# A transformer layer with 32 experts on one core: slot map by one-hot matrices, attention written out on two rings of PSUM banks, expert rows weighted before they are summed

## The chip, the core and the metric

The kernel runs on one core of a Trainium2 chip. Five engines work beside each other, each through its own instruction queue, in order: TensorE (PE in the profile, its weight loads are PEld), VectorE (DVE), ScalarE (ACT), GpSimd (POOL), and SyncE (SP), which here only issues DMAs. They wait for each other by semaphores. The metric is the device time of one execution in microseconds; lower is better.

## The reference

x has 2048 tokens of 256 values. All is float32.

```
xn  = layernorm(x)
# attention: 16 heads of 16, rotary angles, causal
q, k, v = split(xn @ Wqkv.T);  q, k = rope(q), rope(k)
att = softmax(mask(q @ k.T / 4)) @ v @ Wout.T
# gate: 32 experts in 8 groups, the best 4 groups, of them the best 6 experts
s   = sigmoid(xn @ gate_w.T);  w = 2.5 * s[picked] / sum(s[picked])
y   = sum over picked e of w_e * ((silu(xn @ w11[e].T) * (xn @ w33[e].T)) @ w22[e].T)
sh  = (silu(xn @ sw1.T) * (xn @ sw3.T)) @ sw2.T
out = x + att + y + sh
```

## The kernel before

All engines run one program each, in these stages.

**Projections and routing** (16 tiles of 128 tokens). PE turns a normalized tile (`turn_row`), multiplies it with all projection weights (`proj`, L989), and multiplies the shared expert's hidden values (`shared_down`, L1005). DVE normalizes (`norm`, L679, two tiles ahead of the tile in work), rotates q and k (`rope`, L690 to L699), forms the shared expert's hidden values, and adds its result (`shared_add`, L715). After every fourth tile DVE routes those four (`route`, L744 to L779): it picks six experts for each token and leaves their weights in `wgt`. The product of L1005 for tile t waits until tile t-1's result was added.

**Slot map.** Every picked (token, expert) pair gets a slot; an expert owns whole tiles of 128 slots, 128 tiles in all. DVE works out each pair's slot (L803 to L844). POOL then writes each token's number to its slot in DRAM by 96 indirect DMAs (L494); SP reads that list back as `tok_i`.

**Attention.** Heads go in four groups of four. q and k are written as six bf16 terms per value side by side (`prepare`, on POOL, L460 to L467), then turned by PE. Queries go in four chunks of 512; a chunk c has 4(c+1) key blocks of 128, so a group has 40 and the whole 160. For each key block PE makes four heads' scores (`st`, L1106, mask L1109), ACT takes the exponentials (L605), and PE multiplies with the values one block later (`pv`, L1121). The scores need the row maxima beforehand: `mx` strips, 80 for a group (L1081, mask L1084), each two heads by up to 512 keys, which DVE reduces (L875); `mc` splits the maxima in three terms (L886 to L895); `mt` turns them into three extra rows of the queries (L970, L900). At a chunk's end ACT copies the sums (`oe`), PE turns them (`ot`) and DVE divides (L918, L920).

The order is written out beforehand by `weave`: between the score steps of one group it spreads strips and turns of the next, evenly by count. The parts are `opening` and `first` (24 blocks), `body` (40 blocks: the last chunk of a group, then three chunks of the next), run twice in a hardware loop, then after the experts once more, and `last_part` (16 blocks). Each part ends by running dry (`flush`). `Place` counts semaphores for all of it, with loop registers where needed.

PSUM has eight banks. Strips alternate between banks 0+1 and 2+3, scores between 4 and 5, values are in 6, and 7 takes maxima, output transposes and some turns. First-half turns of the next group use 0 and 1. Turned q and k are kept twice, for even and odd groups. Copies of turned q and k are ACT's but for the four `kv` of a group, which are DVE's (L880).

**Experts**, after two bodies. For each of the 128 slot tiles POOL gathers 128 normalized rows from DRAM (L506, eight buffers, released by PE's turn of the tile seven before the newest), PE turns them (L970) and makes gate and up (L1202), ACT and DVE make the gated hidden values (L622, L940, L943), PE turns these and multiplies down (L1215), ACT copies the result (L524) and stores four tiles at a time. SP loads each expert's weights into one of eight buffers when that buffer's expert is through. PE reads the owner of a tile from `owner_row` into a register. From the second eight tiles on, PE, ACT and DVE run in hardware loops of 8, 8 and 4 tiles; in PE's loop the owners of the three tiles before are read anew at its start.

**Combine.** DVE works out six weights for each token (`weigh`, L848 to L852, six times). For each token tile POOL gathers its six result rows (L515, two buffers), and DVE adds them with their weights (`combine`, six instructions at L861), eight tiles within the third body, eight within `last_part`. The output projection (`oT`, `oM`, L1146, added at L913) of the first twelve tiles is spread over `last_part`; the last four follow.

## Time and profile before

| | |
|---|---|
| three runs | 1077.21, 1072.3, 1079.48 us, median 1077.21 |
| the profiled execution | 1078.25 us, its span 1076.5 us |
| PE busy | 912.9 us (85%), mean granted clock 0.924 of full |
| DVE busy | 681.7 us (63%) |
| ACT busy | 522.8 us (49%) |
| POOL busy | 402.6 us (37%) |
| chain that ended last | PE 65%, DVE 16%, issue 6%, ACT 5%, DMA 2%, POOL 2% |

The span goes from the first to the last instruction that the profile shows. The stages lie at 0 to 142 us (projections, routing), 142 to 162 (counts and first turns), 162 to 280 (`first`), 280 to 431 and 431 to 579 (`body` twice), 579 to 819 (experts), 819 to 1002 (`body`), 1002 to 1064 (`last_part`'s blocks), and the last projections to 1076.5. Matmuls overlap in the profile, so busy PE is not PE at its peak. An idle time in brackets stands for the engine just before the instruction, with what released it.

### The profile page before, as it was taken

To read this page: it belongs to the slowest core of one execution; us is meant where nothing else is said; L and a number is where in the kernel's file an instruction comes from. 1 tells how busy PE (TensorE), PEld (TensorE's weight loads), DVE (VectorE), ACT (ScalarE), POOL (GpSimd) and SP (SyncE) were. 2 spreads that over 40 slices of the span, in tenths; PEclk is the share of its full clock that TensorE was granted. 3 is DMA by queue.
4 is the path that set the end of the run, shared out by engine and by line. 5 is a ranking of instruction groups with operands and counts; after the bars stand their busy time and mean duration, and the time that the engine had idled before them with its cause. 6 is when DMAs were issued, how large, how long until landed. Compare 5 with 4: busy or idle time off the path is not lost.

```text
span 1076.5 us, 18808 instructions
## 1 busy us (share of the span) xinstructions
PE 912.9 (85%) x5505; PEld 484.0 (45%) x5507; DVE 681.7 (63%) x1436; ACT 522.8 (49%) x1218; POOL 402.6 (37%) x485
## 2 busy tenths in 40 slices
PE   6688857889788988998898999999996888787896
PEld 3355443333433333434325777777773333222333
DVE  4776636898347887258885555555556568787453
ACT  2222251446576654875563444444444765344561
POOL 1222148777743000314002555555533332233372
PEclk9899876999799999999998999999998999888797
DMA  6000000000000000003101766766493111111152
GB/s 186 1 21 20 22 2 1 2 1 1 2 4 2 1 1 2 2 1 115 43 1 34 206 195 198 219 181 206 131 130 100 51 49 41 30 41 48 54 138 64
DMA packets 47943, 68.49 MB, mean 64 GB/s; under 512 B 12544, under 2 KB 36352, under 8 KB 47872
## 3 DMA queue, kind: packets, MB, share of 16 engines
q0 software_dynamic: 13824, 29.43, 11.5%
q1 hardware_dynamic: 17152, 21.40, 6.5%
q10 hardware_dynamic: 16896, 16.78, 4.7%
q8 instruction: 36, 0.59, 0.2%
q14 instruction: 35, 0.29, 0.1%
HBM read 46.50 MB, written 21.09 MB: 63 GB/s over the span
## 4 chain that ended last, share of the span: by engine, by line
PE 65%; DVE 16%; issue 6%; ACT 5%; DVEq 3%; POOL 2%; DMA 2%; ACTq 0%; SPq 0%
PE bank L1121 11%; PE bank L1106 11%; PE max_banks L1202 10%; PE max_banks L1081 9%; DVE mpart L875 6%; PE bank L1215 5%; PE bank L970 5%; PE max_banks L970 4%; PE max_banks L989 3%; ACT probs L605 3%; PE bank L989 3%; DVE res L861 2%; POOL xn_all L515 2%; ACT turned L524 2%; PE max_banks L1146 1%
## 5 line engine op out<-in xcount | busy, mean ns | idle before, releaser
L605 ACT ACTIVATE probs<-bank 128x512 f32<-128x512 f32 (+3 forms) x640 | 321.4, 532 | 280.5 <-PE bank L1109 150.7
L875 DVE TENSOR_REDUCE mpart<-max_banks 128x2 f32<-128x1024 f32 (+3 forms) x320 | 328.8, 1062 | 112.7 <-PE max_banks L1081 69.6
L1106 PE MATMUL bank<-turned 99*128 99x512 bf16 (+3 forms) x640 | 224.4, 368 | 29.0 <-ACT probs L605 18.1
L1081 PE MATMUL max_banks<-turned 96*128 96x512 bf16 (+3 forms) x640 | 186.8, 363 | 27.7 <-DVE mpart L875 26.0
L506 POOL DMA_INDIRECT turned<-normed_rows,tok_i x128 | 122.3, 956 | 187.3 <-PE max_banks L970 177.2
L1106 PEld LDWEIGHTS bank<-turned 99*128 99x128 bf16 x640 | 60.9, 99 | 233.4 <-ACT probs L605 170.9
L1121 PE MATMUL bank<-probs,V 128*32 128x512 f32 (+3 forms) x1280 | 161.6, 574 | 1.9 <-ACT probs L605 1.9
L515 POOL DMA_INDIRECT xn_all<-expert_rows,slot_i x96 | 92.9, 968 | 164.2 <-DVE res L861 115.1
L1202 PE MATMUL max_banks<-turned,probs 128*128 x512 | 134.5, 386 | 8.0 <-issue 6.2
L460 POOL CAST cat_q<-qk_all 128x512 bf16<-128x512 f32 (+1 forms) x30 | 16.0, 569 | 254.0 <-PE max_banks L970 115.3
L494 POOL DMA_INDIRECT slot_tokens<-token_i,place_i x96 | 92.1, 960 | 29.9 <-issue 29.9
L524 ACT ACTIVATE probs<-bank 128x128 f32<-128x128 f32 (+1 forms) x256 | 83.9, 328 | 28.8 <-PE bank L1215 19.7
L1202 PEld LDWEIGHTS max_banks<-turned,probs 128*128 128x128 f32 x512 | 87.8, 192 | 19.3 <-issue 12.6
L940 DVE SCALAR_TENSOR_TENSOR probs<-probs,max_banks 128x128 f32<-128x128 f32 x128 | 36.9, 288 | 92.6 <-ACT probs L622 91.1
L1081 PEld LDWEIGHTS max_banks<-turned 96*128 96x128 bf16 x640 | 58.9, 101 | 76.3 <-DVE mpart L875 43.5
L622 ACT ACTIVATE probs<-max_banks 128x128 f32<-128x128 f32 x128 | 35.5, 277 | 107.0 <-PE max_banks L1202 107.0
L1215 PE MATMUL bank<-turned,probs 128*128 x256 | 79.6, 394 | 7.0 <-ACT probs L524 4.3
L934 DVE COPY probs<-max_banks 128x256 f32<-128x256 f32 x128 | 53.9, 421 | 13.1 <-PE max_banks L970 7.0
L1109 PE MATMUL bank<-mask_k,identb 128*128 128x128 bf16 x256 | 57.4, 230 | 0.0
L861 DVE SCALAR_TENSOR_TENSOR res<-xn_all,c,res 128x256 f32<-128x256 f32 x96 | 46.6, 485 | 13.5 <-DMA xn_all<-expert_rows,slot_i 6.1
L1084 PE MATMUL max_banks<-mask_q,identb 128*128 128x128 bf16 x256 | 53.7, 229 | 0.0
L524 ACT ACTIVATE turned<-max_banks 128x256 f32<-128x256 f32 (+3 forms) x52 | 36.5, 740 | 31.3 <-PE max_banks L970 31.1
(154 smaller groups left out, 1023.5 us busy)
## 6 DMA issues: line engine op xcount, KB each, us to landing
expert_rows<-probs ACTq DMA_DIRECT2D x32, 512.0 KB, 3.5
turned<-wexp SPq DMA_DIRECT2D x32, 384.0 KB, 3.5
normed_rows<-xn_all SPq DMA_DIRECT2D x4, 512.0 KB, 3.0
turned<-normed_rows,tok_i POOLq DMA_INDIRECT x128, 3.9
out<-res SPq DMA_DIRECT2D x16, 128.0 KB
res<-x SPq DMA_DIRECT2D x1, 1536.0 KB, 9.1
slot_tokens<-token_i,place_i POOLq DMA_INDIRECT x96, 2.1
xn_all<-expert_rows,slot_i POOLq DMA_INDIRECT x96
```

The lines of the kernel that those rows point to most:

```text
L494: gp.indirect_dma_start(tok_dram, bass.IndirectOffsetOnAxis(ap=place_i[:, t, j:j + 1], axis=0), token_i[:, t:t + 1], None).then_inc(s["sca ...
L506: gp.indirect_dma_start(xg[:, n % XR, :], None, xn_dram, bass.IndirectOffsetOnAxis(ap=tok_i[:, n:n + 1], axis=0)).then_inc(rows_in[n % XR] ...
L515: gp.indirect_dma_start(yg[t % 2][:, j, :], None, yg_dram, bass.IndirectOffsetOnAxis(ap=slot_i[:, t, j:j + 1], axis=0)).then_inc(gathered[ ...
L524: return A(dst, src, ACT.Copy)
L605: A(PT[v // 2 % 4][:, v % 2, 0:width], bank[4 + v % 2][:, 0:width], ACT.Exp).then_inc(s["exp_done"], 1)
L875: V.tensor_reduce(mpart[:, t % TPC, 2 * j:2 * j + 2, p], mx2[at.here["ring"] % 2][:, :, 0:w], AX.X, ALU.max).then_inc(s["mx_read"], 1)
L970: return nc.tensor.transpose(dst, src, eye)
L1081: last = mm(ring[:, h, 0:w], q_turned(par, slice(0, KQ), 2 * j + h, t * P, P), k_turned(par, slice(0, KQ), 2 * j + h, p * CH, w), start=Tr ...
L1106: last = mm(bank[4 + v % 2][:, 0:CH - off], k_turned(par, slice(0, KM), h, kb * P, P), q_turned(par, slice(0, KM), h, c * CH + off, CH - o ...
L1121: last = mm(bank[6][VW * h:VW * (h + 1), off:CH], V4[:, kb, h, :], PT[(2 * n + h // 2) % 4][:, h % 2, 0:CH - off], start=kb == 0, stop=kb ...
L1202: last = mm(bank[2 + b % 2][:, 0:2 * INTER], xgT[b % 2][:, c, :], wt_flat[:, bass.ds(at + c * D, D)], start=c == 0, stop=c == DC - 1)
L1215: mm(bank[6 + b % 2][:, 0:D], ehT[b % 2][:, :], wt_flat[:, bass.ds(at + 2 * D, D)], start=True, stop=True).then_inc(s["y_done"], 1)
```

## The change

- **Slot map.** POOL makes for each picked pair two one-hot rows, one of the slot's place in its tile and one of its tile number times the token (192 instructions of 128x128, f16). PE multiplies them, six products for each token tile, adding up in bank 7; DVE copies the result to `tok_i`. No scatter, no list in DRAM.
- **Weights.** Rows of `xn_dram` are 288 wide: 256 values and the token's 32 expert weights (halved, so they take the place of the factor 0.5 in the gated product). A gathered row brings them along; POOL copies the owner's column of each slot tile to `slot_w`, three gathers later, and DVE's second product uses it as its scalar.
- **Sum.** `weigh` and `combine` are gone. The gathered rows are already weighted: one DVE reduction over the six, one add. These steps lie between key blocks 74 and 146 of 160.
- **Attention.** One order for all 160 blocks, no hardware loops, one seam: at group 1, chunk 3 (block 64), where the experts are. That is after as many blocks as `first` and one `body`; before, the experts came one `body` later. What DVE reads (strips, `mt`, `ot`, turned k of groups 1 to 3, output projection) goes through a ring of two bank pairs, 0+1 and 2+3; what ACT reads (scores, turned q, group 0's k) through the ring of 4 and 5. Turns are by chunk, just before that chunk's strips. Turned q is kept once. `mt` is one step for four heads. The token products come between blocks 4 and 21, the first projections of the output from block 146 on.
- **Experts.** Written out for all 128 tiles. Four weight buffers, in the memory of the normalized rows. POOL's work for groups 2 and 3 is in between.
- **Norms** go four tiles ahead instead of two.

```diff
-NB = 8
+NB = 4
 FT = 4
 XR = 8
+HOT = 4
+XW = D + E
+TOKENS_FROM, TOKENS_TO = 4, 21
+EXPERTS_AT = (1, NCH - 1)
+PROJECT_FROM = 146
...
+def due(goals, at):
+    upto = 0
+    for (a0, n0), (a1, n1) in zip(goals, goals[1:]):
+        if at > a0:
+            upto = n0 + -(-(n1 - n0) * (min(at, a1) - a0) // (a1 - a0))
+    return upto
...
+    key_blocks = [(g, c, kb) for g in range(NG) for c in range(NCH) for kb in range(TPC * (c + 1))]
+    scores, score_goals = [], [(0, 0)]
+    for c in range(1, NCH):
+        scores += strips(0, c)
+        score_goals.append((4 * (key_blocks.index((0, c, 0)) - 1), len(scores)))
+    score_goals[-1] = (4 * (key_blocks.index((0, NCH - 1, 0)) - 1), len(scores))
+    for g in range(1, NG):
+        for c in range(NCH):
+            scores += turns(g, c)
+            scores += strips(g, c)
+            if c == 1 and g + 1 < NG:
+                scores.append(("prep", g + 1, 0))
+        if g + 1 < NG:
+            scores.append(("prep", g + 1, 1))
+        score_goals.append((4 * (key_blocks.index((g, NCH - 1, 0)) - 1), len(scores)))
+    tokens = [("tok", t) for t in range(NT)] + [("tokens",)]
+    token_goals = [(0, 0), (4 * TOKENS_FROM, 0), (4 * TOKENS_TO, len(tokens))]
...
+    ends = projections(range(ready))
+    end_goals = [(0, 0), (4 * PROJECT_FROM, 0), (4 * (len(key_blocks) - 1), len(ends))]
+    order = [step for c in range(NCH) for step in turns(0, c)]
+    opening = len(order)
+    order += strips(0, 0) + [("mc", 0, 0), ("mt", 0, 0)]
+    added = sums(range(NT))
+    sum_goals = [(0, 0), (4 * (key_blocks.index((*EXPERTS_AT, 0)) + 10), 0), (4 * PROJECT_FROM, len(added))]
+    fills = [[scores, score_goals, 0], [added, sum_goals, 0], [tokens, token_goals, 0], [ends, end_goals, 0]]
+    later = []
...
+    pending = None
+    for g, c, kb in key_blocks:
+        if (g, c, kb) == (*EXPERTS_AT, 0):
+            values(pending)
+            order.append(later.pop()[1])
+            pending = None
+            before = len(order)
+        order.append(("st", g, c, kb, 0))
...
+def for_scalar(step):
+    return step[0] in ("st", "q") or step[0] == "k" and step[1] == 0
+def for_vector(step):
+    return step[0] in ("mx", "mt", "ot", "oT", "oM") or step[0] == "k" and step[1] > 0
...
-    xn_dram = nc.dram_tensor("normed_rows", [T, D], F32, kind="Internal").ap()
-    tok_dram = nc.dram_tensor("slot_tokens", [SLOTS, 1], U32, kind="Internal").ap()
+    xn_dram = nc.dram_tensor("normed_rows", [T, XW], F32, kind="Internal").ap()
...
+        def q_turned(rows, j, q0, w):
+            return QK[rows, j * T + q0:j * T + q0 + w]
         def k_turned(par, rows, j, k0, w):
-            return QK[rows, bass.ds(par * 2 * HG * T + (HG + j) * T + k0, w)]
+            at = (1 + par) * HG * T + j * T + k0
+            return QK[rows, at:at + w]
...
+                rows = xn_dram[quarter * QT4 * P:(quarter + 1) * QT4 * P, :].rearrange("(t p) d -> p t d", p=P)
+                sp.dma_start(rows[:, :, 0:D], xn_all[:, quarter * QT4:(quarter + 1) * QT4, :]).then_inc(s["xn_stored"], 16)
+                sp.wait_ge(s["routed"], quarter + 1)
+                sp.dma_start(rows[:, :, D:XW], wgt[:, quarter * QT4:(quarter + 1) * QT4, :]).then_inc(s["weights_stored"], 16)
...
+            gp.wait_ge(s["slots_ready"], 1)
             for t in range(NT):
+                if t >= HOT:
+                    gp.wait_ge(s["hot_used"], t - HOT + 1)
                 for j in range(TOPK):
-                    gp.indirect_dma_start(tok_dram, bass.IndirectOffsetOnAxis(ap=place_i[:, t, j:j + 1], axis=0),
-                                          token_i[:, t:t + 1], None).then_inc(s["scattered"], 16)
-            prepare_next(2)
-            prepare_next(3)
+                    gp.tensor_scalar(lo_hot[t % HOT][:, j, :], count_from_1[:, :], lo1[:, t, j:j + 1], None, ALU.is_equal)
+                    last = gp.tensor_scalar(hi_hot[t % HOT][:, j, :], count_from_0[:, :], hi[:, t, j:j + 1],
+                                            token[:, t:t + 1], ALU.is_equal, ALU.mult)
+                last.then_inc(s["hot_made"], 1)
+            prepare_next(1, 1)
+            prepare_next(2, 0)
+            prepare_next(2, 1)
...
+            def take_weights(n):
+                e = gp.value_load(owner_row[0:1, n:n + 1], min_val=0, max_val=E - 1)
+                gp.wait_ge(rows_in[n % XR], 16 * (n // XR + 1))
+                gp.tensor_copy(slot_w[:, n:n + 1], xg[:, n % XR, bass.ds(D + e, 1)]).then_inc(s["slot_w_made"], 1)
             for n in range(SLOT_TILES):
                 if n >= XR:
                     gp.wait_ge(s["exp_x_psum"], n - XR + 1)
+                    gp.wait_ge(s["slot_w_made"], n - XR + 1)
                 gp.indirect_dma_start(xg[:, n % XR, :], None, xn_dram,
                                       bass.IndirectOffsetOnAxis(ap=tok_i[:, n:n + 1], axis=0)).then_inc(rows_in[n % XR], 16)
+                if n >= 3:
+                    take_weights(n - 3)
+            for n in range(SLOT_TILES - 3, SLOT_TILES):
+                take_weights(n)
             for h in range(2):
                 gp.wait_ge(y_stored[h], 16 * (SLOT_TILES // (2 * FT)))
-            for t in range(NT):
-                if t >= 2:
-                    gp.wait_ge(s["combined"], t - 1)
-                for j in range(TOPK):
-                    gp.indirect_dma_start(yg[t % 2][:, j, :], None, yg_dram,
-                                          bass.IndirectOffsetOnAxis(ap=slot_i[:, t, j:j + 1], axis=0)).then_inc(gathered[t % 2], 16)
+            def gather_rows(tiles):
+                for t in tiles:
+                    if t >= 2:
+                        gp.wait_ge(s["rows_summed"], t - 1)
+                    for j in range(TOPK):
+                        gp.indirect_dma_start(yg[t % 2][:, j, :], None, yg_dram,
+                                              bass.IndirectOffsetOnAxis(ap=slot_i[:, t, j:j + 1], axis=0)).then_inc(gathered[t % 2], 16)
+            gp.wait_ge(s["y_done"], SLOT_TILES + 1)
+            gather_rows(range(0, 2))
+            prepare_next(3, 0)
+            gather_rows(range(2, 5))
+            prepare_next(3, 1)
+            gather_rows(range(5, 16))
...
-                V.scalar_tensor_tensor(out=wgt[:, tiles, :], in0=wgt[:, tiles, :], scalar=ROUTE_SCALE,
+                V.scalar_tensor_tensor(out=wgt[:, tiles, :], in0=wgt[:, tiles, :], scalar=0.5 * ROUTE_SCALE,
                                        in1=wsum[:, tiles].unsqueeze(2).to_broadcast([P, QT4, E]),
-                                       op0=ALU.mult, op1=ALU.mult)
+                                       op0=ALU.mult, op1=ALU.mult).then_inc(s["routed"], 1)
...
-            norm(0)
-            norm(1)
+            for t in range(4):
+                norm(t)
             dve.wait_ge(s["tables_in"], 16 * 2)
             for t in range(NT):
-                if t + 2 < NT:
-                    norm(t + 2)
+                if 2 <= t < NT - 4:
+                    norm(t + 4)
                 rope(t, t % 2)
                 shared_act(t, t % 2, t < 2)
                 if t >= 2:
                     shared_add(t - 2)
                 if t == 1:
                     statistics(LATE, 2)
+                    norm(4)
+                    norm(5)
...
-            def weigh(j):
-                V.tensor_tensor(wsel[:, :, :], key[:, :, :], slot[:, :, j:j + 1].to_broadcast([P, NT, E]), ALU.is_equal)
-                dve.drain()
-                V.tensor_tensor(wsel[:, :, :], wsel[:, :, :], wgt[:, :, :], ALU.mult)
-                dve.drain()
-                V.tensor_reduce(c6[:, :, j], wsel[:, :, :], AX.X, ALU.add)
-                dve.drain()
-            def combine(t):
-                dve.wait_ge(gathered[t % 2], 16 * TOPK * (t // 2 + 1))
-                for j in range(TOPK):
-                    dve.drain()
-                    last = V.scalar_tensor_tensor(out=res[:, t, :], in0=yg[t % 2][:, j, :], scalar=c6[:, t, j:j + 1],
-                                                  in1=res[:, t, :], op0=ALU.mult, op1=ALU.add)
-                last.then_inc(s["combined"], 1)
...
+                    elif step[0] == "sum":
+                        t = step[1]
+                        dve.wait_ge(gathered[t % 2], 16 * TOPK * (t // 2 + 1))
+                        V.tensor_reduce(ysum[t % 2][:, :], yg[t % 2][:, :, :].rearrange("p j d -> p d j"), AX.X, ALU.add
+                                        ).then_inc(s["rows_summed"], 1)
+                        dve.drain()
+                        V.tensor_tensor(res[:, t, :], res[:, t, :], ysum[t % 2][:, :], ALU.add)
...
+                dve.wait_ge(s["slot_w_made"], n + 1)
+                dve.drain()
+                V.scalar_tensor_tensor(out=eh[n % 2][:, :], in0=em[n % 2][:, :], scalar=slot_w[:, n:n + 1],
+                                       in1=bank[2 + n % 2][:, INTER:2 * INTER],
                                        op0=ALU.mult, op1=ALU.mult).then_inc(s["exp_h_ready"], 1)
...
+            def attend(steps):
+                for step in steps:
+                    n = D_AT.get(step)
+                    if n is not None:
+                        ring, full = d_ring[n % 2], s["vector_bank_full"]
+                        if n >= 2:
+                            pe.wait_ge(s["vector_bank_read"], n - 1)
+                    n = A_AT.get(step)
+                    if n is not None:
+                        ring, full = a_ring[n % 2], s["scalar_bank_full"]
+                        if n >= 2:
+                            pe.wait_ge(s["scalar_bank_read"], n - 1)
...
+                        if step == strips(g, c)[0]:
+                            for turned_to in turns(g, c):
+                                if turned_to in A_AT:
+                                    pe.wait_ge(s["scalar_bank_read"], A_AT[turned_to] + 1)
+                                else:
+                                    pe.wait_ge(s["vector_bank_read"], D_AT[turned_to] + 1)
...
+                    elif step[0] == "tok":
+                        t = step[1]
+                        pe.wait_ge(s["hot_made"], t + 1)
+                        for j in range(TOPK):
+                            last = mm(gu_bank[:, 0:SLOT_TILES], lo_hot[t % HOT][:, j, :], hi_hot[t % HOT][:, j, :],
+                                      start=t == 0 and j == 0, stop=t == NT - 1 and j == TOPK - 1)
+                        last.then_inc(s["hot_used"], 1)
...
+            for n in range(SLOT_TILES + 3):
+                if n < SLOT_TILES:
+                    rows(n)
+                if 1 <= n <= SLOT_TILES:
+                    gate_up(n - 1)
+                if 2 <= n <= SLOT_TILES + 1:
+                    hidden(n - 2)
                 if n >= 3:
-                    down(n - 3, n - 3, n < 5)
-            with pe.Fori(1, SLOT_TILES // (2 * FT)) as i:
-                for b in range(2 * FT):
-                    n = 2 * FT * i + b
-                    rows(n, b, i)
-                    gate_up(n - 1, (b - 1) % (2 * FT), ("loop", b - 1))
-                    if b < 2 * FT - 1:
-                        weights(n, ("loop", b))
-                    hidden(n - 2, (b - 2) % (2 * FT))
-                    down(n - 3, (b - 3) % (2 * FT), key=("loop", b - 3))
-            gate_up(SLOT_TILES - 1, 1)
-            hidden(SLOT_TILES - 2, 0)
-            down(SLOT_TILES - 3, 1)
-            hidden(SLOT_TILES - 1, 1)
-            down(SLOT_TILES - 2, 0)
-            down(SLOT_TILES - 1, 1)
+                    down(n - 3)
```

## Rows read from the trace of the kernel before

**Rows 1.** Windows by stage: length; PE, PEld, DVE, ACT, POOL busy (instructions); clock, DMA.
```profile
0.00:142.00 142.00, 105.28 (x320) 60.57 (x323) 93.64 (x363) 37.25 (x122) 32.33 (x81) 0.88 0.16 48
...
162.00:280.00 118.00, 98.58 (x636) 40.33 (x636) 94.14 (x124) 49.11 (x100) 91.06 (x99) 0.86 0.02 1
280.00:431.00 151.00, 133.41 (x976) 55.74 (x976) 98.65 (x129) 93.75 (x177) 34.76 (x43) 0.95 0.01 2
431.00:579.00 148.00, 132.30 (x977) 55.23 (x978) 97.23 (x128) 93.76 (x177) 28.67 (x36) 0.96 0.10 29
579.00:819.00 240.00, 223.78 (x1152) 176.96 (x1152) 124.39 (x388) 106.52 (x384) 114.62 (x120) 0.99 0.64 173
819.00:1002.00 183.00, 144.50 (x976) 57.45 (x976) 130.88 (x191) 93.46 (x177) 57.86 (x60) 0.88 0.16 47
1002.00:1064.00 62.00, 52.76 (x284) 22.08 (x284) 33.16 (x75) 33.52 (x65) 35.07 (x36) 0.89 0.36 102
```

**Rows 2.** Timeline around the first routing: start, length, engine, instruction, [idle before].
```profile
49.98 0.41 DVE L679 TENSOR_SCALAR xn_all<-res,turned 128x256 f32<-128x256 f32 x1
...
50.45 0.69 PE L970 MATMUL max_banks<-ident,xn_all 128*128 128x128 f32 x2 [4.84 <-DVE xn_all L679]
...
53.38 0.41 DVE L715 TENSOR_TENSOR res<-res,bank 128x256 f32<-128x256 f32 x1
...
56.61 1.03 PE L1005 MATMUL bank<-probs,turned 128*128 128x256 f32 x4
```

**Rows 3.** Timeline: POOL at the start, PE while it turns queries.
```profile
4.87 0.29 POOL L436 TENSOR_SCALAR_AFFINE_SELECT identb<-identb 128x128 bf16<-128x128 bf16 x1
...
5.84 0.18 POOL L446 CAST tile_at<-tile_i 128x1 f32<-128x1 int32 x1
...
151.31 0.65 PE L970 MATMUL max_banks<-identb,cat_q 128*96 128x128 bf16 x8 [0.26 <-ACT turned L524]
...
162.24 0.10 PEld L1084 LDWEIGHTS max_banks<-mask_q,identb 128*128 128x128 bf16 x1
```

**Rows 4.** Timeline at the end of the first attention part.
```profile
276.46 0.28 ACT L605 ACTIVATE probs<-bank 128x128 f32<-128x128 f32 x1 [1.00 <-PE bank L1109]
...
278.25 1.09 PE L970 MATMUL bank<-ident,oT 128*128 128x128 f32 x4 [0.81 <-ACT oT L524]
...
281.10 0.60 ACT L605 ACTIVATE probs<-bank 128x512 f32<-128x512 f32 x1 [2.99 <-PE bank L1106]
```

**Rows 5.** Groups by line and shape: count, busy us, mean ns, idle before.
```profile
L875 DVE TENSOR_REDUCE mpart<-max_banks 128x2 f32<-128x1024 f32 x224 | 267.6, 1223 | 82.6 <-PE max_banks L1081 69.6 <-PE max_banks L1084 11.2
...
L861 DVE SCALAR_TENSOR_TENSOR res<-xn_all,c,res 128x256 f32<-128x256 f32 x96 | 46.6, 485 | 13.5 <-DMA xn_all<-expert_rows,slot_i 6.1 <-issue 0.4
...
L880 DVE COPY turned<-max_banks 99x1024 bf16 x8 | 5.5, 692 | 20.7 <-PE max_banks L970 20.7
...
L852 DVE TENSOR_REDUCE c<-xn_all 128x16 f32<-128x512 f32 x6 | 4.1, 689 | 0.4
```

**Rows 6.** Timeline of POOL among the experts.
```profile
596.44 0.96 POOL L506 DMA_INDIRECT turned<-normed_rows,tok_i  x1 [2.42 <-PE max_banks L970]
...
606.48 0.95 POOL L506 DMA_INDIRECT turned<-normed_rows,tok_i  x1 [0.67 <-PE max_banks L970]
608.11 0.95 POOL L506 DMA_INDIRECT turned<-normed_rows,tok_i  x1 [0.67 <-PE max_banks L970]
611.26 0.95 POOL L506 DMA_INDIRECT turned<-normed_rows,tok_i  x1 [2.20 <-PE max_banks L970]
```

**Rows 7.** Timeline of the last key blocks: PE, POOL, DVE.
```profile
1041.94 1.07 PE L1121 MATMUL bank<-probs,V 128*32 128x512 f32 x8
...
1044.88 1.06 PE L1121 MATMUL bank<-probs,V 128*32 128x512 f32 x8
...
1055.71 0.96 POOL L515 DMA_INDIRECT xn_all<-expert_rows,slot_i  x1 [0.30 <-issue]
...
1058.54 3.28 DVE L861 SCALAR_TENSOR_TENSOR res<-xn_all,c,res 128x256 f32<-128x256 f32 x6 [1.26 <-DMA xn_all<-expert_rows,slot_i]
```

## What the change was predicted to do

> **What bounds the kernel now.** I read the page first for which engine is busy, then the windows by stage, then the timeline at the seams between stages, and last the groups of instructions by shape for prices. The windows [rows 1] show a kernel that runs from one bound to the next. Projections and routing take 142 us with PE at 74% and DVE at 66%. Two rounds of attention of 40 key blocks each take 151 and 148 us, PE near 89%. The experts take 240 us for 128 slot tiles, PE 93%. The third round, the same PE work as the second, takes 183 us: there DVE is 34 us busier and the clock is 0.88 instead of 0.96. The last 16 key blocks take 62 us. So almost everything stands on PE, but the places where PE waits belong to other engines, and the change moves those.
>
> **Projections.** The normalization of tile t+4 instead of t+2 goes ahead of tile t's rotation. Today, after each routing of a quarter, DVE reaches the next norm at 49.98 and PE, idle 4.84 us, starts its transposes at 50.45, ending the tile's projections at 56.61 where L1005 starts [rows 2]. With the norm long done PE runs transposes and projections meanwhile, but then meets the next DVE wait: the shared expert's product needs the bank that the add at 53.38, 0.41 long, frees. It starts at about 53.8 instead of 56.61, 2.8 us earlier. Three quarters have this seam: **-8 us** (between 0, if the cold start only moves, and 3 x 4.84 = 15). The norms after the second statistics come no earlier, so nothing is gained there. The stores of weights into the wider rows sit on SP's queue, which has nothing else due then.
>
> **Token map.** The 96 scatters leave POOL; nothing on PE waited for them, so this is worth nothing by itself. In their place come 192 one-hot instructions of 128x128 on POOL. The nearest row is a 128x128 select, 0.29 us long [rows 3]; 192 of them are 56 us, and at twice that 111 us. They have from about 164 us (after one half of the next group's parts) to key block 21 at about 265 us, so even 0.5 us each fits. PE gets 96 small matmuls between blocks 4 and 21. Eight transposes with their loads take 0.65 us, so 0.08 each, and a bf16 load of the attention takes 0.10 [rows 3]: 8 to 10 us, in a stage where PE is 84% busy [rows 1]. I take **+9 us** (0 if they fall into waits).
>
> **Seams of attention.** Before, five orders are each run dry: the last exponential of one starts at 276.46, then come values, copy, transposes at 278.25, division, and the next part's first exponential starts at 281.10 [rows 4]. That gap is 4.4 us; about 0.6 us of values and 1.1 us of transposes is work anyway, 2.7 us is loss. The change keeps one seam, at the experts, and removes three: **-8 us** (0 to 13). The transposes of the maxima become one step instead of two; the wait for the max terms stays. Nothing for that.
>
> **The two rings.** In groups 1 to 3, 24 copies of turned keys are DVE's, 0.69 us each [rows 5], where 12 were before; ACT loses as many, about as long. But now turns, maxima's transposes and output transposes pass through the pair of banks that the strips use: 24 + 16 + 16 = 56 steps, each of which PE can issue only when the strip two back is read. A strip's reduction takes 1.22 us [rows 5], so the bounds are 0 and 56 x 1.22 = 68 us. Since one to three score steps stand between two strip steps, PE mostly has the bank by then; each chunk's first strip also waits for its turned keys and queries now, 12 times. I take **+5 us**, near the lower end.
>
> **Experts.** POOL's gathers show PE's pace: 1.63 us from 606.48 to 608.11, and 3.15 us to 611.26, with a similar gap before 596.44 [rows 6]; 14.8 us for eight tiles where 8 x 1.63 = 13.0. 128 x 1.63 = 209 of the 240 us; the rest is a start of 3 us and 15 loop edges. After the change every engine's code is straight and the loads of the expert's number are no longer repeated at each edge. If all edges go, the stage is 212 us. What stands against it is POOL. It now fetches a number, waits, and copies one weight column per tile behind each gather. Back to back, a gather costs 0.96 plus 0.30 of issue [rows 7], a one-element cast 0.18 [rows 3]: 1.44 us at least. The number's load and the wait are in no row; they cost between nothing and three further issue gaps of 0.30, so POOL's pace is 1.44 to 2.34 us. I take one gap: 1.75 us, slower than PE's 1.63. The stage is 128 x 1.75 + 3 = 227: **-13 us**. DVE's second product waits for that column, but POOL is four tiles ahead of it. Four weight buffers instead of eight still give some three experts of lead, and a transfer only starts behind an expert's last tile, so I put nothing for it. Rows of 1152 bytes instead of 1024 add about 2 MB where DMA is 64% busy [rows 1]: nothing.
>
> The edges fit a rule in the Trainium skill, "Runtime: NRT & Kernel Launch", Instruction fetch mechanics: a taken branch out of the fetched window stalls, while straight code is streamed. The gap at 611.26 agrees with it, though its share against the repeated loads is not told apart. By that rule alone the stage would be 212 us.
>
> **Combine.** Before, DVE makes the weights after the experts: 18 operations like the 0.69 us reduction, 12.4 us with 0.07 us between them near 14, and adds rows, 6 x 0.485 = 2.9 us a tile plus drains, 3.3 [rows 5]; eight tiles in the third round, 26 us. The round is 183 - 148 = 35 us longer than the one before it [rows 1]; 3 us of that is ACT's wait for its last store, which stays. The other **-32 us** go. In their place 16 tiles are each summed by one reduction over 6 x 256. A reduction of 512 takes 0.69 and one of 1024 1.22 us [rows 5], so 1536 takes 1.76; with an add of 0.41 [rows 2] and a drain 2.26 us, 36 us in all, spread over blocks 74 to 146. Of the old 40 us DVE work 32 showed, 0.8. Single pieces of 2.26 us find more slack, as DVE is only 66% busy in a plain round [rows 1]; I take 0.6: **+22 us** (0 to 36).
>
> A rule speaks against that reduction: the Trainium skill's "SBUF — State Buffer", on SBUF cachelines, says that reads which leave a 16-byte line each time pay a penalty. The reduction reads with 1 KB between elements. No DVE row here reads SBUF so; it is a rival below.
>
> **The last blocks.** Before, the last eight tiles' gathers are strung on DVE's sums: 0.96 + 0.30 us each up to 1055.71, the last sum at 1058.54 [rows 7]. Now the gathers are done by block 146. Two value steps are 2.94 us apart (1041.94 to 1044.88) with output transposes between them; 16 such blocks plus part of the projections are 51 us instead of 62: **-10 us**. POOL makes the last group's parts between gathers; by the step counts both halves are ready about 10 blocks ahead of need.
>
> **Sum:** -8 + 9 - 8 + 5 - 13 - 32 + 22 - 10 = -35. The profiled execution took 1078.25 us, its span 1076.5, the median of the runs is 1077.21, so they stand within 1 us. 1078 - 35 = **1043 us**.
>
> **Rivals.**
> 1. **The experts run at PE's pace.** The load hides in the gather's issue gap. For it: POOL idles 0.67 us per tile now, seen as 1.63 less 0.96 [rows 6]. Stage 212 instead of 227: 1028 us. Chance 0.20.
> 2. **POOL becomes the bound of the experts, and the kernel slower.** Place: the column copy behind each gather. Each 0.1 us per tile is 12.8 us. At 2.02 us per tile all gain is gone, at 2.10 the kernel is 1% slower, at the upper end of 2.34 it is 1043 + 128 x 0.59 = 1119 us. For it: 0.37 us of room only; against: a register load on PE hides in 1.63 us beside 18 other instructions. Chance 0.14.
> 3. **The sum is dear.** If strided reads double the reduction, each sum is 4.0 us, 64 us, of which 0.8 shows: 51 instead of 22, 1072 us. The cacheline rule would give this. Chance 0.12.
> 4. **The shared ring.** If half of the 68 us shows, 34 instead of 5: 1072 us. For it: PE already waits on DVE within rounds, and the round has 80 strips. Against: the order puts scores between. Chance 0.12.
>
> That the change doesn't do what it says I give no chance: every step is in the orders.
>
> **Numbers.** The forecast has 0.42, with its own range of 1030 to 1058. 1% of 1077 is 11 us, about what can be told from no change: faster means under 1066. All of the forecast and rival 1 are there, and a third of rivals 3 and 4: 0.70. Same, the rest of rivals 3 and 4: 0.16. Slower, rival 2: 0.14. The range goes from 1015 (rival 1 with cheaper sums) to 1082, which leaves out most of rival 2 and little below.
>
> **What would show it.** Windows of the new trace: projections 134 us or less; one gap of 4 us between attention parts instead of four; the stretch of experts near 227, with POOL's gathers about 1.75 us apart and no eight-tile rhythm; the reduction at 1.8 us; key blocks in the later rounds at about 3.9 us with DVE's idle time still there; the last sum well before the last block. The prediction fails if gathers are more than 2.0 us apart, if the reduction takes over 3 us, or if PE's waits on strips grow by tens of us.

## The result

The changed kernel takes 1113.8 us (median of 10 runs, 1108.8 to 1119.5), the kernel before 1079.4 us beside it (1072.3 to 1083.3, 10 runs): ratio 1.032, 95% interval 1.029 to 1.035. It is **slower by 3.2%**, where 1043 us was forecast, with 1082 as the upper end. The profiled execution has a span of 1110.5 us, 34.0 more than before; the mean granted clock fell from 0.924 to 0.906.

**The profile after.** The windows by stage, cut where the new stages begin and end (length; busy time of PE, PEld, DVE, ACT, POOL with counts; clock, DMA share, GB/s):

```profile
0.00:141.00 141.00, 106.22 (x322) 61.46 (x324) 93.50 (x364) 37.59 (x122) 33.32 (x84) 0.89 0.17 49
162.00:324.00 162.00, 120.53 (x754) 51.93 (x755) 93.64 (x110) 53.32 (x105) 140.91 (x206) 0.78 0.03 8
324.00:472.00 148.00, 132.30 (x964) 53.25 (x962) 98.12 (x120) 89.08 (x170) 29.87 (x41) 0.96 0.04 9
472.00:697.00 225.00, 219.33 (x1152) 177.98 (x1152) 124.62 (x384) 105.97 (x384) 140.58 (x243) 0.99 0.75 202
697.00:876.00 179.00, 148.88 (x998) 60.36 (x998) 121.59 (x135) 94.42 (x180) 72.61 (x82) 0.89 0.15 43
876.00:1047.00 171.00, 140.00 (x937) 55.40 (x935) 124.33 (x134) 88.77 (x172) 40.56 (x42) 0.90 0.12 33
1047.00:1099.00 52.00, 47.34 (x282) 20.91 (x280) 10.84 (x26) 30.70 (x61) 0.00 (x0) 0.96 0.10 32
```

Against [rows 1] two places stand out. The first part of attention, 162 to 324, is the work that took 118 us, with the 96 token products added; PE is busy 74% of it, the clock is 0.78, and POOL is at work 141 of 162 us. And the two rounds behind the experts take 179 and 171 us, with clocks of 0.89 and 0.90, where a plain round takes 148 at 0.96: the long round is no longer one but two.

To see exactly where the two kernels part, I took in both traces the start of ACT's copy of a finished chunk's output (the operation into `oT`, 16 times); between two of them lies one chunk's work. Every number is a start time or a difference of two:

| from, to (group, chunk) | before | after | difference |
|---|---|---|---|
| start to g0 c0 (projections, routing, first 4 blocks) | 203.5 | 201.5 | -2.0 |
| to g0 c2 (8 + 12 blocks, the token map) | 74.0 | 121.2 | **+47.1** |
| to g0 c3 | 67.2 | 60.6 | -6.6 |
| to g1 c2 | 83.4 | 86.1 | +2.7 |
| to g3 c2 (experts, combine, 80 blocks) | 571.2 | 575.5 | +4.3 |
| to g3 c3 (last 16 blocks) | 62.6 | 52.5 | -10.1 |
| to the end | 14.5 | 13.2 | -1.4 |

They add up to +34.0. The token map loses 47 us; and the stretch that was to give back most of the time gives nothing.

**What the two new pieces of work cost.** Groups by line and shape (count, then busy us, mean ns, idle before): the token map's two instructions on POOL, and the sum on DVE:

```profile
L507 POOL TENSOR_SCALAR turned<-turned 128x128 f16<-128x128 f16 x96 | 76.2, 794 | 0.0
L506 POOL TENSOR_SCALAR turned<-turned 128x128 f16<-128x128 f16 x96 | 57.3, 597 | 6.0 <-PE bank L1134 5.8
...
L914 DVE TENSOR_REDUCE turned<-xn_all 128x256 f32<-128x1536 f32 x16 | 44.8, 2802 | 0.0
```

The first two had been priced by POOL's select at 0.29 us [rows 3], the third at 1.76. They take 0.60, 0.79 and 2.80. Durations of POOL are rough in a profile, so the starts must agree with them. They do; POOL's timeline has starts 0.61, 0.77 and 0.59 us apart:

```profile
162.05 0.61 POOL L506 TENSOR_SCALAR turned<-turned 128x128 f16<-128x128 f16 x1 [0.19 <-issue]
162.66 0.79 POOL L507 TENSOR_SCALAR turned<-turned 128x128 f16<-128x128 f16 x1
163.43 0.60 POOL L506 TENSOR_SCALAR turned<-turned 128x128 f16<-128x128 f16 x1
164.02 0.80 POOL L507 TENSOR_SCALAR turned<-turned 128x128 f16<-128x128 f16 x1
```

PE's longest waits between 162 and 324 (us in total, times, longest) name who is late, and PE's timeline shows it once per token tile, 8.15 us apart; six pairs of 1.37 by the starts above are 8.2:

```profile
PE bank L1134 <- POOL turned L507: 27.7, 10, 4.8
```

```profile
241.31 0.82 PE L1134 MATMUL bank<-turned 128*128 128x128 f16 x6 [2.21 <-POOL turned L507]
...
249.46 0.82 PE L1134 MATMUL bank<-turned 128*128 128x128 f16 x6 [3.21 <-POOL turned L507]
...
257.61 0.51 PE L1134 MATMUL bank<-turned 128*128 128x128 f16 x6 [1.28 <-POOL turned L507]
```

The waits alone are 28 of the 47 us, and experiment 1 puts 5 on the products themselves. The likely cause of the other 14 is PE's work at the lower of the clock's two levels: the stretch's mean is 0.78 against 0.86. Behind the first two of the three waits shown six products take 0.82 us, at a granted clock of 0.50; behind the third they still take 0.51, at 1.00, and the clock falls at 258.15, half a microsecond later.

**The sum among the strips.** DVE's timeline in the second round behind the experts, and PE's longest wait between 780 and 1090:

```profile
895.88 1.56 DVE L875 TENSOR_REDUCE mpart<-vector_banks 128x2 f32<-128x1024 f32 x2 [1.06 <-PE vector_banks L1073]
...
897.35 2.82 DVE L914 TENSOR_REDUCE turned<-xn_all 128x256 f32<-128x1536 f32 x1
...
900.60 1.55 DVE L875 TENSOR_REDUCE mpart<-vector_banks 128x2 f32<-128x1024 f32 x2
```

```profile
PE vector_banks L1073 <- DVE mpart L875: 26.3, 14, 3.5
```

DVE leaves the strips for 3.25 us, the reduction and the add behind it. PE has two strip banks ahead of it, fills them, and waits for the strip behind the sum: 14 waits, 26.3 us.

**The experts.** POOL's timeline among them, which answers to [rows 6]:

```profile
559.98 0.98 POOL L529 DMA_INDIRECT turned<-normed_rows,tok_i  x1 [0.45 <-PE vector_banks L966]
560.96 0.19 POOL L523 COPY slot_w<-turned 128x1 f32 x1
561.61 0.98 POOL L529 DMA_INDIRECT turned<-normed_rows,tok_i  x1 [0.45 <-PE vector_banks L966]
```

The stage takes 225 us, where 227 was forecast, but not for the reason given: the pace is 1.63 us, POOL is idle 0.45 of it, and it is PE that releases it.

### The profile page after: what moved, and what is told of

It is laid out like the page before. It is cut to its first block, busy times and chain, and to the rows that moved or that the text cites. A ratio compares the mean times of both kernels' runs of the same rounds, so it can differ in the third digit from the quotient of the medians.

```text
span 1110.5 us, 18302 instructions
## 1 busy us (share of the span) xinstructions
PE 937.3 (84%) x5601; PEld 497.7 (45%) x5602; DVE 678.4 (61%) x1317; ACT 515.5 (46%) x1206; POOL 468.3 (42%) x712
## 4 chain that ended last, share of the span: by engine, by line
PE 47%; DVE 16%; POOL 11%; issue 8%; DMA 6%; ACT 5%; DVEq 5%; POOLq 3%; ACTq 0%; SPq 0%
PE bank L1108 10%; PE bank L1093 9%; PE vector_banks L1073 8%; DVE mpart L875 7%; POOL turned L507 5%; PE vector_banks L966 5%; DMA turned<-normed_rows,tok_i 5%; POOL turned L506 4%; PE vector_banks L1173 3%; PE vector_banks L985 3%; ACT probs L647 3%; DVE turned L914 2%; POOLq L521 2%; PE bank L966 2%; DVEq L916 2%
## 5 line engine op out<-in xcount | busy, mean ns | idle before, releaser
L875 DVE TENSOR_REDUCE mpart<-vector_banks 128x2 f32<-128x1024 f32 (+3 forms) x320 | 328.8, 1062 | 139.6 <-PE vector_banks L1073 99.0
L1073 PE MATMUL vector_banks<-turned 96*128 96x512 bf16 (+3 forms) x640 | 196.0, 379 | 39.3 <-DVE mpart L875 35.8
L1173 PE MATMUL vector_banks<-xn_all,probs 128*128 x512 | 136.4, 389 | 3.8 <-issue 1.8
L1073 PEld LDWEIGHTS vector_banks<-turned 96*128 96x128 bf16 x640 | 60.9, 105 | 91.2 <-DVE mpart L875 53.9
L1173 PEld LDWEIGHTS vector_banks<-xn_all,probs 128*128 128x128 f32 x512 | 88.0, 192 | 17.1 <-issue 9.1
L944 DVE SCALAR_TENSOR_TENSOR probs<-probs,vector_banks 128x128 f32<-128x128 f32 x128 | 36.8, 288 | 86.1 <-ACT probs L662 86.1
L1186 PE MATMUL bank<-xn_all,probs 128*128 x256 | 76.7, 382 | 0.0
L507 POOL TENSOR_SCALAR turned<-turned 128x128 f16<-128x128 f16 x96 | 76.2, 794 | 0.0
L559 ACT ACTIVATE turned<-bank 128x256 f32<-128x256 f32 (+4 forms) x96 | 55.0, 637 | 38.2 <-PE bank L966 38.2
L506 POOL TENSOR_SCALAR turned<-turned 128x128 f16<-128x128 f16 x96 | 57.3, 597 | 6.0 <-PE bank L1134 5.8
L1076 PE MATMUL vector_banks<-mask_q,identb 128*128 128x128 bf16 x256 | 55.6, 235 | 0.0
L938 DVE COPY probs<-vector_banks 128x256 f32<-128x256 f32 x128 | 53.5, 418 | 1.9 <-PE vector_banks L966 1.6
```

The lines of the kernel that those rows point to most:

```text
L506: gp.tensor_scalar(lo_hot[t % HOT][:, j, :], count_from_1[:, :], lo1[:, t, j:j + 1], None, ALU.is_equal)
L507: last = gp.tensor_scalar(hi_hot[t % HOT][:, j, :], count_from_0[:, :], hi[:, t, j:j + 1], token[:, t:t + 1], ALU.is_equal, ALU.mult)
L559: return A(dst, src, ACT.Copy)
L875: V.tensor_reduce(mpart[:, t % TPC, 2 * j:2 * j + 2, p], ring[:, :, 0:w], AX.X, ALU.max).then_inc(s["vector_bank_read"], 1)
L1073: last = mm(ring[:, h, 0:w], q_turned(slice(0, KQ), 2 * j + h, t * P, P), k_turned(par, slice(0, KQ), 2 * j + h, p * CH, w), start=True, s ...
L1173: last = mm(bank[2 + n % 2][:, 0:2 * INTER], xgT[n % 2][:, c, :], wt_flat[:, bass.ds(at + c * D, D)], start=c == 0, stop=c == DC - 1)
```

## The experiments

Theory: two prices were wrong, the one-hot instructions on POOL (133 us instead of 56, late for a PE that wants them by key block 21) and the strided sums on DVE. Rivals: the shared ring of banks, and POOL's column copy at the experts. A third question was why the earlier norms gained so little. Experiments 1 to 4, 8, 11 and 12 are one execution each; 1 to 4 compute something else than the reference and only serve to take a cost away. In the edits long lines are shortened by "...".

**1. Only the first four token tiles' one-hots are made, and used again.**

```
-            for t in range(NT):
-                if t >= HOT:
-                    gp.wait_ge(s["hot_used"], t - HOT + 1)
+            for t in range(HOT):
...
-                        pe.wait_ge(s["hot_made"], t + 1)
+                        pe.wait_ge(s["hot_made"], min(t + 1, HOT))
```

> The changed kernel, but POOL makes the one-hot rows of the first four token tiles only and PE multiplies these four times over, so the slots' tokens are other ones than the reference's; all PE work, all gathers and all waits but POOL's pace stay. Theory (POOL's 192 one-hot instructions at 0.60 and 0.79 us, 8.3 us a token tile, hold PE back in key blocks 4 to 24): the two chunks of 8 and 12 blocks of group 0, 121 us long in the changed kernel and 74 before, fall to 80 to 86, the whole to about 1075 us. Rival (the stall is PE's own 96 products and the strips' shared ring): both chunks stay above 110 us and the whole at 1105 to 1112.

Measured: 1088.2 us (the kernel before beside it: 1080.0). The chunks of 8 and 12 blocks take 79.2 us instead of 121.2; PE has all its 96 products to do and no wait for POOL. So 42 of the 47 us are POOL's lateness, and 5 are PE's work for the map. The whole fell by 24 us of span and not 42, and missed the 1075 us expected: from g1 c2 to g1 c3, where the experts lie, it took 315 us instead of 301. There the repeated tokens make many slots gather the same row, and POOL waits 36 us on DMA for its columns, against 15 in the changed kernel. I took this for a side effect of the wrong tokens. Experiment 5, with the right tokens, has 300 us there, which fits.

**2. The sum reads its 1536 elements in order.**

```
-  yg[t % 2][:, :, :].rearrange("p j d -> p d j"), AX.X
+  yg[t % 2][:, :, :].rearrange("p j d -> p (j d)").rearrange("p (d j) -> p d j", j=TOPK), AX.X
```

> The changed kernel, but the reduction over six rows reads its 1536 values in the order in which they lie in memory, so it adds other values; count, sizes and places of all instructions are the same. Theory (the stride of 1 KB between elements makes it 2.80 us): it falls to 1.7 to 1.8 us, as the 1.05 ns per value of the strips give, and the whole by 10 to 16 us. Rival (a reduction from SBUF into 256 results costs 2.8 us in any order, by the number of results): 2.8 us and no change.

Measured: 1084.2 us, span 1082.5. The same reduction, of the same size, by its group:

```profile
L914 DVE TENSOR_REDUCE turned<-xn_all 128x256 f32<-128x1536 f32 x16 | 27.9, 1743 | 0.0
```

1.74 us, what the prediction had (1.76) and 1.06 less than strided. 16 x 1.06 = 17 us of DVE work are gone, and the span is 28.0 shorter, where at most 16 was expected: 26 of them between g1 c2 and g3 c3.

**3. No reduction: one of the six rows is added.**

```
-                        V.tensor_reduce(ysum[t % 2][:, :], yg[t % 2]..., AX.X, ALU.add).then_inc(s["rows_summed"], 1)
-                        dve.drain()
-                        V.tensor_tensor(res[:, t, :], res[:, t, :], ysum[t % 2][:, :], ALU.add)
+                        V.tensor_tensor(res[:, t, :], res[:, t, :], yg[t % 2][:, 0, :], ALU.add).then_inc(s["rows_summed"], 1)
```

> The changed kernel without the 16 reductions: only the first of six gathered rows is added, 0.42 us; gathers stay. Theory (each sum, 2.80 + 0.42 + drain = 3.3 us, shows at 0.7 to 1.0 of its length): the 96 key blocks after the experts, 400 us in the changed kernel, fall by 31 to 45 us. Rival (the shared ring of strips, turns and outputs is what makes these blocks slow): they fall by less than 20 us and stay above 380.

Measured: 1064.9 us, span 1063.1. From g1 c2 to g3 c3 it takes 582.3 us instead of 628.0: 45.8 us for 45 us of reductions, just above the 31 to 45 expected. PE's waits, in the same stretch as above, and two windows behind the experts:

```profile
PE vector_banks L963 <- DVE mcat L895: 9.1, 6, 2.8
...
PE vector_banks L1070 <- DVE mpart L875: 0.9, 3, 0.4
```

```profile
697.00:850.00 153.00, 134.85 (x968) 54.57 (x968) 100.04 (x124) 91.27 (x174) 72.17 (x82) 0.95 0.18 51
850.00:1000.00 150.00, 135.11 (x972) 55.11 (x969) 101.76 (x129) 92.44 (x178) 39.72 (x42) 0.96 0.13 38
```

The waits on strips fall from 26.3 to 0.9 us, and the clock is back at 0.95 and 0.96. With the sums gone the rounds come within 2 to 5 us of the 148 of [rows 1], with the shared ring in place: the ring costs little.

**4. No column: POOL copies none, and DVE's second product takes 0.5 instead.**

```
-                    gp.wait_ge(s["slot_w_made"], n - XR + 1)
...
-                if n >= 3:
-                    take_weights(n - 3)
-            for n in range(SLOT_TILES - 3, SLOT_TILES):
-                take_weights(n)
...
-                dve.wait_ge(s["slot_w_made"], n + 1)
...
-                ... scalar=slot_w[:, n:n + 1], ...
+                ... scalar=0.5, ...
```

> The changed kernel without POOL's copy of the weight column, its register load and its waits; the gated product uses 0.5 instead of the slot's weight. Experts take 225 us in the changed kernel. Theory (PE's pace of 1.69 us per tile bounds the middle of the stage, POOL only now and then): 215 to 225 us. Rival, from the prediction (POOL's gather, load and copy bound it at 1.75 us): 212 us or less, at 1.63 us per tile.

Measured: 1109.4 us. From g1 c2 to g1 c3 it takes 297.4 us instead of 301.3. The column is worth 4 us of 225 at most, for experiment 2, which keeps it, has 297.1 in this stretch; POOL does not bound the experts.

**5. The token map has until block 48.** PE's goals for the products are stretched from key block 21 to 48. POOL makes the next group's second half of the parts behind the tenth token tile, so that they don't come late, and the one-hots' memory moved to where nothing is in use then; DVE waits once for a store of the weights in exchange.

```
-TOKENS_FROM, TOKENS_TO = 4, 21
+TOKENS_FROM, TOKENS_TO = 4, 48
...
                 last.then_inc(s["hot_made"], 1)
-            prepare_next(1, 1)
+                if t == 9:
+                    prepare_next(1, 1)
...
+            dve.wait_ge(s["weights_stored"], 16 * 4)
             attend(early)
```

> All work is done; the 96 token products are due between key blocks 4 and 48 instead of 4 and 21, and POOL makes the next group's second half of the parts after the tenth token tile instead of after the last. Theory (POOL's 133 us of one-hots only cost because PE had to have the products by block 21): the chunks of 8 and 12 blocks of group 0 together fall from 121 to about 80 us as with the reused one-hots, the experts keep their 225 us, the whole falls by 36 to 42 us, to 1072 to 1078 us. Rival (POOL's and DVE's shared use of memory slows the whole round whatever is due when, or the parts of the next group come late): the wait moves to the chunk of 16 blocks or to the first chunk of group 1, and the whole falls by less than 20 us, to 1094 or more.

Measured: 1071.9 us, 0.992 of before (0.989 to 0.995). The chunks of 8 and 12 blocks take 77.7 us, where before has 74.0. The one-hots still cost POOL 135 us; PE no longer waits for them.

**6. The sum by adds.** One add of 3 x 256 in place, then three of 256, all of them on consecutive elements.

```
-                        V.tensor_reduce(ysum[t % 2][:, :], yg[t % 2]..., AX.X, ALU.add)
-                        V.tensor_tensor(res[:, t, :], res[:, t, :], ysum[t % 2][:, :], ALU.add)
+                        V.tensor_tensor(y[:, 0:3, :], y[:, 0:3, :], y[:, 3:6, :], ALU.add)
+                        dve.drain()
+                        V.tensor_tensor(y[:, 0, :], y[:, 0, :], y[:, 1, :], ALU.add)
+                        V.tensor_tensor(res[:, t, :], res[:, t, :], y[:, 2, :], ALU.add)
+                        dve.drain()
+                        V.tensor_tensor(res[:, t, :], res[:, t, :], y[:, 0, :], ALU.add).then_inc(s["rows_summed"], 1)
```

> All work is done; the sum of six rows is made of adds that read and write consecutive elements (one of 768, two of 256, one into the residual) instead of the strided reduction of 1536. Theory (the reduction's stride is what is dear, and a sum's DVE time shows at about 1.5 in the rounds): by the row of the 256-wide adds, 0.41 us, and an estimated 0.9 us for 768, the adds take 2.1 us and two more drains, against 2.8 + 0.41 for the reduction and its add; 16 x 1 us saved, at 1.5 some 20 us less: 1088 to 1100 us. Rival (what the sums cost is not the reduction's length but their drains and places between the strips): four operations with three drains are as dear as two, 1108 to 1116 us.

Measured: 1088.7 us, 1.009 of before (1.005 to 1.013), span 1088.5, 22.0 less. The wide add's group, one sum up to the next strip, and PE's longest wait:

```profile
L915 DVE TENSOR_TENSOR xn_all<-xn_all 128x768 f32<-128x768 f32 x16 | 15.6, 977 | 0.0
```

```profile
901.81 0.95 DVE L915 TENSOR_TENSOR xn_all<-xn_all 128x768 f32<-128x768 f32 x1
...
904.01 3.48 DVE L875 TENSOR_REDUCE mpart<-vector_banks 128x2 f32<-128x1024 f32 x3
```

```profile
PE vector_banks L1076 <- DVE mpart L875: 14.4, 13, 3.2
```

A sum takes DVE from the strips for 2.20 us instead of 3.25; 17 us of DVE work gone give 22 us, where experiment 2 got 28 for as much. PE's waits on the strips are alike in the two: 14.4 us in 13 here, 15.9 us in 16 in experiment 2, against 26.3 in 14. A wait is 0.8 to 0.9 us shorter on average for a sum that is 1.05 shorter. Why experiment 2 gained more is open.

**7. Both.**

> Both edits: token products due by block 48, and sums by adds. If the two causes are independent the savings add up: 1114 - 38 - 16 to 20, 1055 to 1062 us, faster than the kernel before by 1.5 to 2%. If the second is only seen because PE's clock or DVE's backlog comes from the first, the savings overlap, and it stays at 1066 or above.

Measured: **1043.5 us**, 0.971 of before (0.965 to 0.976), span 1040.4. It is below the 1055 to 1062 expected. By the ratios to the kernel before, which rest on all runs, the first edit saves 1.032 - 0.992 = 0.040, the second 1.032 - 1.009 = 0.023, together 0.063, and both edits in one kernel save 1.032 - 0.971 = 0.061: the savings add up, within the intervals, so the two causes are independent. The spans of the profiled executions, one of each kernel, give 39.3 + 22.0 = 61.3 against 70.1; the ratios do not bear out that surplus. The windows from the first part of attention to the last full round, cut as above:

```profile
162.00:282.00 120.00, 103.11 (x732) 44.22 (x729) 93.06 (x112) 54.12 (x107) 103.97 (x152) 0.89 0.04 11
282.00:430.00 148.00, 131.41 (x992) 54.89 (x988) 98.05 (x119) 87.91 (x167) 66.75 (x96) 0.98 0.04 9
430.00:654.00 224.00, 218.49 (x1160) 177.71 (x1158) 124.94 (x385) 106.15 (x384) 140.56 (x243) 0.99 0.74 203
654.00:823.00 169.00, 143.48 (x988) 57.18 (x988) 114.96 (x149) 93.96 (x179) 72.83 (x82) 0.91 0.16 45
823.00:980.00 157.00, 133.54 (x947) 52.12 (x944) 114.73 (x154) 89.05 (x172) 39.66 (x42) 0.96 0.12 36
```

The first part is at 120 us, the rounds behind the experts at 169 and 157 instead of 179 and 171.

**8. The prices by themselves.** Operations are added at the start (POOL) and at the end (DVE), while little else runs.

```
+ POOL, 6 each, 128x128 f16: compare with token[:, 0:1]; with 5.0; with 5.0, times 3.0;
+        with token[:, 0:1], times token[:, 1:2]; tensor_copy; and 2 subtractions of 128x768 (broadcast)
+ DVE, 3 each: compare 128x128 bf16 with a column; the same times a column; the reduction of 1536
+        strided and in order; add of 768; add of 256
```

> The kernel with some operations added: ahead of all work POOL makes six each of 128x128 comparisons against a number in the instruction or against a column of numbers, with and without a second operation, copies to f16, and two broadcast subtractions of 128x768; at the end DVE makes, with a drain between, 128x128 comparisons, the reduction of 1536 read with a stride of 1 KB and in order, and adds of 768 and 256. Theory A (POOL pays per element and per ALU step): the comparison takes 0.6 us whatever its operand is, the two-step one 0.8 us, the copy about 0.2 us as the cast in the kernel before, 768 wide subtractions about 6 x 0.4 us. Theory B (it is the column operand that is dear): the comparison against a number in the instruction takes about 0.3 us like the select, against a column 0.6. The reduction of 1536 takes 1.7 to 1.8 us in order and 2.8 us strided, also with nothing else at work; if it is as short strided when nothing else runs, contention and not the stride made it dear.

Measured, groups of POOL in the first 60 us, in the order of their cost (L463 compares with a column, L465 with a number, L467 with a number and multiplies, L469 does so with two columns):

```profile
L469 POOL TENSOR_SCALAR turned<-turned 128x128 f16<-128x128 f16 x6 | 5.6, 950 | 0.1
L467 POOL TENSOR_SCALAR turned<-turned 128x128 f16<-128x128 f16 x6 | 4.0, 666 | 0.4
L463 POOL TENSOR_SCALAR turned<-turned 128x128 f16<-128x128 f16 x6 | 3.8, 651 | 0.0
L465 POOL TENSOR_SCALAR turned<-turned 128x128 f16<-128x128 f16 x6 | 3.2, 527 | 0.4
L473 POOL TENSOR_TENSOR turned<-turned 128x768 f16<-128x768 f16 x2 | 2.9, 1459 | 0.0
L471 POOL COPY turned<-turned 128x128 f16<-128x128 f16 x6 | 1.5, 284 | 0.0
```

and of DVE:

```profile
1109.20 0.25 DVE L978 TENSOR_SCALAR onesb<-identb,tile_at 128x128 bf16<-128x128 bf16 x1
...
1110.70 2.74 DVE L986 TENSOR_REDUCE turned<-xn_all 128x256 f32<-128x1536 f32 x1
...
1119.14 1.75 DVE L992 TENSOR_REDUCE turned<-xn_all 128x256 f32<-128x1536 f32 x1
```

It is arithmetic that is dear on POOL, not only the column: a copy of the size takes 0.28 us, like the select that I priced by, the cheapest comparison 0.53; each operand from a column adds 0.12 to 0.14 and a second operation the same 0.14. So of the two theories the first is nearer, without being right: the operand counts too. The mean in the kernel, 0.60 and 0.79, is below the 0.65 and 0.95 here, which I can't explain. And the stride alone makes the reduction dear: 2.74 us with nothing beside it, 1.75 in order.

**9. The norms two tiles ahead again**, on the kernel of experiment 7:

```
-            for t in range(4):
-                norm(t)
+            norm(0)
+            norm(1)
...
-                if 2 <= t < NT - 4:
-                    norm(t + 4)
+                if t + 2 < NT:
+                    norm(t + 2)
...
-                    norm(4)
-                    norm(5)
```

> The kernel with both cures (token products due by block 48, sums by adds), and the norms again two tiles ahead of the rotation, as before the change. Theory (the norms' early place gained next to nothing, since PE then waits for DVE's add into the residual, which stands behind norm, rotation and activation): the projections and routing end 1 to 2 us later than in the kernel with both cures, the whole is 1044 to 1046 us. Rival (the four-ahead norms gained the 8 us forecast and something else ate them): they end 8 us later, the whole at 1051.

Measured: 1050.1 us, 0.973 of before (0.970 to 0.977); span 5.9 us longer than in 7. The projections end 3.8 us later (143.18 against 139.35). Neither theory's size: the earlier norms are worth about half of the 8 us forecast. PE's waits before 143 show what became of the rest, first in the kernel of 7, then here:

```profile
PE bank L1007 <- DVE res L739: 19.2, 5, 5.8
PE vector_banks L972 <- DVE xn_all L703: 13.9, 2, 9.0
```

```profile
PE vector_banks L970 <- DVE xn_all L703: 28.0, 5, 9.0
PE bank L1005 <- DVE res L739: 8.2, 2, 5.6
```

The early norms take 14.1 us of waits away, and 11.0 come back as waits on the add into `res`.

**10. DVE's add first behind a routing**, on the kernel of 7:

```
+                routed = t >= QT4 and t % QT4 == 0
+                if routed:
+                    shared_add(t - 2)
                 if 2 <= t < NT - 4:
                     norm(t + 4)
...
-                if t >= 2:
+                if t >= 2 and not routed:
                     shared_add(t - 2)
```

> The kernel with both cures, and behind each of the first three routings DVE does the add of the shared expert's result first, ahead of the norm, rotation and activation of the next tile. Theory (that add is what PE waits for behind each routing): it comes 50.8 instead of 54.2 us, 3.3 us earlier, in three quarters; the projections end 7 to 10 us earlier, and with PE's clock less often fallen perhaps 12: the whole 1031 to 1037 us. Rival (PE then waits for the next thing that DVE makes after the routing, the activation or the rotated tile's bank): less than 3 us, 1041 or more.

Measured: **1037.7 us**, 0.961 of before (0.959 to 0.963), against 0.973 for experiment 9, measured beside it. The projections end 4.4 us earlier than in 7 (134.91). PE's timeline after the first routing, in the changed kernel and then here:

```profile
54.72 2.05 PE L1001 MATMUL bank<-probs,turned 128*128 128x256 f32 x4 [3.74 <-DVE res L737]
```

```profile
51.03 1.10 PE L1010 MATMUL bank<-probs,turned 128*128 128x256 f32 x4 [0.34 <-DVE res L739]
54.34 0.69 PE L975 MATMUL bank<-ident,turned 128*128 128x128 f32 x2 [2.21 <-DVE turned L733]
```

In the kernel of 7 the product is at 54.63, behind a wait of 3.73. Here it starts 3.6 us earlier, behind 0.34; then PE waits 2.2 us for the activation. The theory had the cause, the rival the next wait: 4.4 us instead of 7 to 10.

**11, 12. Two and five more copies of the column on POOL**, on the kernel of 7:

```
+                for k in range(2):
+                    gp.tensor_copy(spare[:, k, n:n + 1], xg[:, n % XR, bass.ds(D + e, 1)])
                 gp.tensor_copy(slot_w[:, n:n + 1], ...)
```

> The kernel with both cures, where POOL copies the weight column three times instead of once per slot tile (two go to a place that nobody reads). Theory (the experts stand on PE; POOL's own work is 1.63 - 0.45 = 1.18 us per tile): 0.38 us more per tile fit into POOL's 0.45 us of idle time; the stage grows by 0 to 5 us. Rival (the stage stands on POOL's row of gather, register and column, and PE only follows): it grows by 128 x 0.38 = 49 us.

> As the one with two more copies, with five more. Theory (0.45 us of room): POOL's pace is 1.18 + 0.95 = 2.13 us and becomes the bound; against the 1.69 us per tile of the stage it grows by 128 x 0.44 = 56 us (50 to 64). Rival (a stage that stands on POOL now): 128 x 0.95 = 122 us. Rival (columns are not in anybody's way): nothing.

Measured: 1046.6 and 1067.2 us. From g1 c2 to g1 c3 the kernel of 7 takes 294.5 us, with two more copies 294.8, as the theory had it, with five more 316.1. POOL's timeline with five more:

```profile
561.05 0.98 POOL L534 DMA_INDIRECT turned<-normed_rows,tok_i  x1 [0.16 <-issue]
562.03 0.66 POOL L527 CAST spare<-turned 128x1 f16 x5
562.63 0.17 POOL L528 COPY slot_w<-turned 128x1 f32 x1
562.97 0.98 POOL L534 DMA_INDIRECT turned<-normed_rows,tok_i  x1 [0.16 <-issue]
```

Here nothing releases POOL but itself: a pace of 1.92 us, and the stage grows by 21.6. The theory's direction holds and its size does not (56): five copies in a row take 0.60 us up to the next start, not 0.95. Nor is it 128 x (1.92 - 1.63) = 37 us: PE's stage had late tiles before, 14 of the 127 gaps between gathers over 2.0 us, and with five more copies only 2 are left. Without them POOL's own pace is 1.92 - 0.60 = 1.32 us, 0.3 below PE's.

## Why the prediction was wrong

**The token map is the step that failed first** (+9 forecast, +47 measured). The prediction took the price of 192 comparisons from a select, allowed twice that (0.58 us), and said that up to 0.5 us each fits before block 21; twice the select, 111 us, was already more than the 101 us up to there. Measured are 0.597 and 0.794, 0.70 on average, beyond its own bound; and no rival and no sign of failure stood for that case. Nearer rows were in the kernel before: POOL's subtractions on f32 took 0.67 us for 128x256 and 1.15 for 128x512 (means of their groups), on a straight line 0.43 for 128x128, and that for one operation; a select is nearer to a copy. What does fit is PE's part: 3.7 (experiment 5) to 5 us (experiment 1) for the products instead of 9. The Trainium skill, "GPSIMD Engine Reference", Performance versus the Vector engine, puts POOL at roughly twice DVE's time for an elementwise add. No run here times that add on both; a comparison of 128x128 with a column takes 0.25 us on DVE (bf16) and 0.65 on POOL (f16) in experiment 8, 2.6 times.

**The sums are the second** (+22 forecast). Both factors were too low: a sum is 3.25 us long instead of 2.26, and shows in full (45.8 us of 45 in experiment 3) instead of at 0.6. This is rival 3. The Trainium skill's rule on SBUF cachelines ("SBUF — State Buffer"), which the prediction cites, has the direction, and the trace agrees: with its 1 KB stride the reduction takes 2.80 us, in order 1.74. That is a factor of 1.6, where rival 3 took 2. The share of 0.6 was argued from DVE's mean idle time of a third. But the idle time lies in pieces of about 1 us between strips (1.06 ahead of the strips at 895.88), PE is two strips ahead at most, and a sum of 3.25 us makes it wait: 26.3 us in 14 waits, 0.9 without the sums. That is 25 of the 45.8 us; the other 20 came with the clock, 0.89 and 0.90 with the sums and 0.95 and 0.96 without. It fits that 17 us of DVE work taken away gave 28 us (experiment 2) and 22 (experiment 6). How much of that surplus is the clock and how much the length of the single piece is not told apart.

**The norms** (-8 forecast): -3.8 in the same kernel (experiment 9), and -1.7 between before and after (142.27 to 140.58 for the end of the projections). The step saw the next wait, the add, and dated it by the timeline of before, where it was done at 53.79. But two more norms stood ahead of the routing, 0.41 us each, and the first norm behind it started at 50.76 instead of 49.98: the add started at 54.16 and the product at 54.72, on a PE that had idled 3.74 us and ran at the lower clock, 2.05 us for what takes 1.03. Experiment 10 shows that wait by taking it away.

**The experts** (-13 forecast, -15 measured): right sum, wrong mechanism. The loop edges went, the pace is PE's 1.63 us where I had POOL at 1.75; the load of the expert's number takes POOL's sequencer 0.29 us and a register operation 0.15 (559.75 to 560.22), but beside the gather that is busy from 559.98 to 560.96, so no issue gap is added and POOL needs 1.32. The stage is 225 and not 212 us because single tiles still slip (between 480 and 680, 14 of 115 gaps between gathers are over 2.0 us, 12.9 us above the pace together). PE's trace has eight idle gaps there, of 0.11 to 0.41 us and 2.2 together, all ahead of the gate product L1173: five put down to the DMA of an expert's weights, a wait for which the prediction had nothing, and three to nothing that the profile shows. The rest is not traced. Rival 1 had this mechanism, rival 2 is refuted by experiments 4, 11 and 12.

**Seams** (-8 forecast): g0 c3 is 6.6 us shorter, and it held most of one seam, whose gap was 4.4 us and its loss 2.7, so it gained something else too, which is not shown; the other two lie in stretches with more in them and can't be read by themselves. **The rings** (+5): experiment 3's rounds at 153 and 150 us against 148 bound them at 7; rival 4 is refuted. **The last blocks**: -10 forecast, -10.1 measured. **Combine** (-32): with experiment 3 the stretch from g1 c2 to g3 c2 is 529.6 us, 41.6 less than before; 15 of it are the experts', so combine, two seams and rings gave 27 where their terms were about -33; 16 adds of 0.45 us are left in that experiment, 7 us, which would make up the difference.

So with the two prices put right, -35 + 38 + 24 + 4 for the norms is +31; measured +34. The prediction named three signs of failure; the one on waits for strips came true, gathers 2.0 us apart and a reduction over 3 us did not. It is a coincidence that 1043 us is also what the kernel with both cures takes.

## What to carry to other kernels

Price an instruction by rows of the same kind of work on that engine (arithmetic by arithmetic, with its operands), and where the text says "up to so much fits", work out the other side as a rival. Hidden work must arrive in time as well as fit: POOL's 133 to 135 us of one-hots cost 4 us, products included, when these were due at POOL's pace, and 47 us when they were due by block 21. DVE serves PE here in a ring of two banks: its mean idle time of a third hid nothing of 16 sums of 3.25 us. Compare the length of one such piece with the idle gap between two strips, here about 1 us.

## What was not expected of the hardware

- POOL, 128x128 f16: copy 0.28 us, comparison with a number 0.53, with a column 0.65, with a column and times a column 0.95; 128x768 in one subtraction 1.46 us (experiment 8). Whether one broadcast instruction is cheaper than six comparisons was not tried.
- DVE, reduction of 1536 f32 to 256: 2.74 to 2.80 us with a stride of 1 KB, 1.74 to 1.75 in order (changed kernel, experiments 2 and 8).
- In experiment 1, where many slots gather the same rows of DRAM, the experts' stretch was 14 us longer and POOL waited 36 us for gathers to land instead of 15; the repeated rows are the likely cause, not tried by themselves.
- One-column copies on POOL: 0.19 us for one behind a gather; five in a row take 0.60 us up to the start of the next (experiment 12).
